# GpSimd's constants and weight splits cut into pieces behind VectorE's subtractions

**Trace summary.** The page is one execution under the profiler, slowest core; times in us unless marked ns, Lnnn a source line. Parts: engine busy times, 40 slices in busy tenths (PEclk is TensorE's granted clock), DMA queues, the critical chain, the costliest instruction groups (busy, mean ns, idle before and its releaser), DMA issues.

```text
span 1206.8 us, 16034 instructions
## 1 busy us (share of the span) xinstructions
PE 1131.4 (94%) x5356; PEld 842.3 (70%) x5356; DVE 869.5 (72%) x1546; ACT 684.4 (57%) x844; POOL 325.7 (27%) x226
## 2 busy tenths in 40 slices
PE   5899999999999999999999999999999989967767
PEld 3667777777777777777777777777777667644546
DVE  5777777666677777777766667777777766778878
ACT  3555565566656555565556655556556555455655
POOL 5532221332211111111111221112111234465531
PEclk9899999999999999999999999999999999979878
DMA  6000000000000000000000000000000000000001
GB/s 169 20 21 20 3 9 2 1 1 0 0 0 0 0 0 0 0 0 0 0 0 0 0 0 0 0 0 1 1 1 1 1 1 1 1 1 2 1 1 35
DMA packets 8974, 8.75 MB, mean 7 GB/s; under 512 B 3011, under 2 KB 7686, under 8 KB 8838
## 3 DMA queue, kind: packets, MB, share of 16 engines
q1 hardware_dynamic: 4758, 6.40, 1.7%
q10 hardware_dynamic: 4176, 1.84, 0.6%
HBM read 7.19 MB, written 1.05 MB: 7 GB/s over the span
## 4 chain that ended last, share of the span: by engine, by line
PE 81%; DVE 13%; ACT 2%; issue 2%; DMA 1%; POOL 0%; DVEq 0%; ACTq 0%
PE ps L1243 21%; PE ps L1245 21%; PE ps L1244 21%; PE ps L1271 10%; PE ps L1513 2%; DVE max_part L897 2%; DVE p_lo L912 2%; DVE x_centred L858 1%; DVE gmax L1143 1%; PE ps L1250 1%; DVE tile_stats L839 1%; DMA ctxT<-in_ctxT_dram 1%; DVE gsum L1150 1%; PE ps L1277 1%; ACT x_centred L553 1%
## 5 line engine op out<-in xcount | busy, mean ns | idle before, releaser
L592 ACT ACTIVATE p_hi<-ps 128x1024 fp32r<-128x1024 f32 x256 | 262.8, 1026 | 366.8 <-PE ps L1245 366.8
L897 DVE TENSOR_REDUCE max_part<-ps 128x1 f32<-128x512 f32 x512 | 337.0, 685 | 86.0 <-PE ps L1271 85.9
L471 POOL TENSOR_TENSOR p_lo<-p_full,p_hi 128x1024 fp32r<-128x1024 f32 x64 | 152.1, 2397 | 686.7 <-ACT p_full L598 686.7
L598 ACT ACTIVATE p_full<-ps 128x1024 f32<-128x1024 f32 x256 | 261.0, 1019 | 0.0
L912 DVE TENSOR_TENSOR p_lo<-p_full,p_hi 128x1024 fp32r<-128x1024 f32 x192 | 240.4, 1252 | 1.0
L1271 PE MATMUL ps<-ctxT_hi,q_hi 96*128 96x512 f32 x512 | 206.7, 413 | 9.7 <-DVE max_part L897 9.2
L1243 PE MATMUL ps<-q_hi,ctxT_hi 100*128 100x512 f32 x512 | 206.4, 403 | 0.9 <-DVE q_hi L907 0.9
L1243 PE MATMUL ps<-p_hi,ctx_hi 128*97 128x512 f32 x512 | 204.9, 400 | 0.6 <-DVE p_lo L912 0.6
L1245 PE MATMUL ps<-q_hi,ctxT_lo 100*128 100x512 f32 x512 | 202.7, 396 | 0.0
L1244 PE MATMUL ps<-q_lo,ctxT_hi 100*128 100x512 f32 x512 | 202.3, 395 | 0.0
L1245 PE MATMUL ps<-p_hi,ctx_lo 128*97 128x512 f32 x512 | 201.9, 394 | 0.0
(11 more groups left out here) (247 smaller groups left out, 1271.7 us busy)
## 6 DMA issues: line engine op xcount, KB each, us to landing
weight_stage<-in_w_dram SPq DMA_DIRECT2D x3, 576.0 KB, 3.4
x_tok<-in_x_dram ACTq DMA_DIRECT2D x4, 256.0 KB, 6.1
out_dram<-x_tok SPq DMA_DIRECT2D x4, 256.0 KB, 2.3
ctx_k<-in_ctx_dram ACTq DMA_DIRECT2D x1, 768.0 KB, 15.0
ctxT<-in_ctxT_dram SPq DMA_DIRECT2D x1, 768.0 KB, 9.4
wq0T<-in_wq_dram SPq DMA_DIRECT2D x1, 512.0 KB, 3.8
wo<-in_wo_dram SPq DMA_DIRECT2D x1, 512.0 KB, 11.2
wk0T<-in_wk_dram SPq DMA_DIRECT2D x1, 384.0 KB, 5.1
```

What stands on the lines that cost most here:

```text
L471: pool.tensor_tensor(p_lo[:, j % 4, :], p_f[:, j % 2, :], f32(p_hi[:, j % 4, :]), ALU.subtract).then_inc(pl_pool_done, 1)
L592: nc.scalar.activation(p_hi[:, j % 4, :], src, ACT.Exp, scale=SCORE0).then_inc(ph_done, 1)
L598: nc.scalar.activation(p_f[:, j % 2, :], src, ACT.Exp, scale=SCORE0).then_inc(pf_done, 1)
L897: nc.vector.reduce_max(mx_part[:, k // NC, k % NC:k % NC + 1], ps[:, max_bank(k, first), :], axis=AX).then_inc(mx_read, 1)
```

**Starting point.**

| | before |
|---|---|
| median of 3 runs (lowest, highest) | 1207.85 us (1207.14, 1209.04) |
| time of the profiled execution | 1208.53 us |
| its span | 1206.8 us |
| TensorE matmul busy | 1131.4 us (94%) |
| VectorE busy | 869.5 us (72%) |
| ScalarE busy | 684.4 us (57%) |
| GpSimd busy | 325.7 us (27%) |
| chain that ended last | PE 81%, DVE 13%, ACT 2%, issue 2% |
| granted TensorE clock, mean; from 50 to 55 us | 0.979; 0.66 |

**Reference program.**

```python
q = einsum('bnq,qi->bni', x, Wq); k = context @ Wk; v = context @ Wv      # 8 heads of 128
sim = einsum('hid,hjd->hij', q, k) * SCALE
mean = sim.mean(-1, keepdims=True)
sim = (sim - mean) * 1.5 + mean
out = einsum('hij,hjd->hid', softmax(sim), v)     # then Wout and a bias
...
a = silu(x @ w1) * (x @ w3); y = einsum(a, w2, c)          # 16 experts and a shared one
...
h = relu(out @ W1 + b1) @ W2 + b2                          # second layer
w_t = sign(w) * (abs(w) > 0.5 * mean(abs(w)))              # ternary weights of the last block
```

**Change tried.** GpSimd's later constants, weight splits and ternary weights become one generator that is cut into pieces; the three large weight arrays (1152 columns) are handled in two halves of 576. After each of VectorE's six subtractions of a unit (in units 0 to 7, until the pieces are used up) GpSimd waits for the semaphore of that subtraction and then does one piece. The constant `sel` is made last instead of first, and TensorE waits for it before the expert stage.

```diff
--- before.py
+++ after.py
@@ -245,7 +245,7 @@
         MX_FROM = [sum(MX_SLOTS[:s]) for s in range(PAIRS + 1)]
         CREDIT = 2
         LN_TURN = 3
-        C_REST = 6
+        C_REST = 5
 
         POOL_LOW = 2
 
@@ -421,8 +421,17 @@
             pool.wait_ge(A_hi_done, 1)
             link(pool.tensor_tensor(A_lo[:], A_full, f32(A_hi[:]), ALU.subtract))
 
-            def later_constants():
-
+            def inverse_root(k, n):
+
+                pool.wait_ge(ln_var, NC * (k - 1) + n + 1)
+                i = slice(n * TC, (n + 1) * TC)
+                pool.tensor_tensor(row_scale[:, i], row_var[:, i], powers[:, 0, :], ALU.pow).then_inc(ln_root, 1)
+                if k == 4:
+                    pool.tensor_tensor(row_rms[:, i], mean_var[:, i, 1], powers[:, 1, :], ALU.pow).then_inc(rms_root, 1)
+
+            def constants_and_weights():
+
+                half = FT * P // 2
                 pool.memset(half_mean[:], 0.5 / (P * FF)).then_inc(c_rest, 1)
                 pool.memset(ones_col[:], 1.0).then_inc(c_rest, 1)
                 link(pool.memset(mask16[:], 1.0))
@@ -430,48 +439,55 @@
                                         pattern=[[-HD, H1]], channel_multiplier=1))
                 pool.affine_select(out=mask16[:], in_=mask16[:], compare_op=ALU.is_ge, fill=0.0, base=HD - 1,
                                    pattern=[[HD, H1]], channel_multiplier=-1).then_inc(c_rest, 1)
+                yield
                 link(pool.memset(earlier[:], 1.0))
                 pool.affine_select(out=earlier[:], in_=earlier[:], compare_op=ALU.is_gt, fill=0.0, base=0,
                                    pattern=[[1, 4], [-1, 4]], channel_multiplier=0).then_inc(c_rest, 1)
+                yield
+                for k, (name, hi, lo) in enumerate(to_split):
+                    n = t[name].shape[1]
+                    parts = [slice(a, min(a + half, n)) for a in range(0, n, half)]
+                    pool.wait_ge(ld_stage, 16 * (k + 1))
+                    for part in parts:
+                        last = pool.tensor_copy(hi[:, part], stage[:, part])
+                        if part is parts[-1]:
+                            last.then_inc(w_split, 1)
+                        yield
+                    pool.wait_ge(w_split, 2 * k + 1)
+                    for part in parts:
+                        last = pool.tensor_tensor(lo[:, part], stage[:, part], f32(hi[:, part]), ALU.subtract)
+                        if part is parts[-1]:
+                            last.then_inc(w_split, 1)
+                        yield
+                for k in range(2):
+                    if k:
+                        pool.wait_ge(tern_done, k)
+                    pool.wait_ge(thr_done, 1)
+                    link(pool.tensor_scalar(neg_part[:], wt_raw[:, k, :], nthr[:, k:k + 1], None, ALU.is_lt))
+                    yield
+                    link(pool.tensor_scalar(wt_raw[:, k, :], wt_raw[:, k, :], thr[:, k:k + 1], None, ALU.is_gt))
+                    yield
+                    pool.tensor_tensor(wt[:, k, :], wt_raw[:, k, :], neg_part[:], ALU.subtract).then_inc(tern_done, 1)
+                    yield
                 for k, base in ((0, 0), (1, -2 * E)):
                     link(pool.memset(sel_parts[:, k], 1.0))
+                    yield
                     v = sel_parts[:, k].rearrange("e t (h f) -> e t h f", h=2)
                     link(pool.affine_select(out=v, in_=v, compare_op=ALU.is_equal, fill=0.0, base=base,
                                             pattern=[[-2, FT - 1], [-1, 2], [0, P // 2]], channel_multiplier=1))
-                pool.tensor_tensor(sel[:], sel_parts[:, 0], sel_parts[:, 1], ALU.add).then_inc(c_rest, 1)
-
-            def inverse_root(k, n):
-
-                pool.wait_ge(ln_var, NC * (k - 1) + n + 1)
-                i = slice(n * TC, (n + 1) * TC)
-                pool.tensor_tensor(row_scale[:, i], row_var[:, i], powers[:, 0, :], ALU.pow).then_inc(ln_root, 1)
-                if k == 4:
-                    pool.tensor_tensor(row_rms[:, i], mean_var[:, i, 1], powers[:, 1, :], ALU.pow).then_inc(rms_root, 1)
-
-            def split_weights(k):
-                name, hi, lo = to_split[k]
-                n = t[name].shape[1]
-                pool.wait_ge(ld_stage, 16 * (k + 1))
-                pool.tensor_copy(hi, stage[:, 0:n]).then_inc(w_split, 1)
-                pool.wait_ge(w_split, 2 * k + 1)
-                pool.tensor_tensor(lo, stage[:, 0:n], f32(hi), ALU.subtract).then_inc(w_split, 1)
-
-            def ternary_weights(k):
-
-                if k:
-                    pool.wait_ge(tern_done, k)
-                pool.wait_ge(thr_done, 1)
-                link(pool.tensor_scalar(neg_part[:], wt_raw[:, k, :], nthr[:, k:k + 1], None, ALU.is_lt))
-                link(pool.tensor_scalar(wt_raw[:, k, :], wt_raw[:, k, :], thr[:, k:k + 1], None, ALU.is_gt))
-                pool.tensor_tensor(wt[:, k, :], wt_raw[:, k, :], neg_part[:], ALU.subtract).then_inc(tern_done, 1)
-
+                    yield
+                pool.tensor_tensor(sel[:, 0:4], sel_parts[:, 0, 0:4], sel_parts[:, 1, 0:4], ALU.add)
+                yield
+                pool.tensor_tensor(sel[:, 4:8], sel_parts[:, 0, 4:8], sel_parts[:, 1, 4:8], ALU.add).then_inc(c_rest, 1)
+
+            pieces = constants_and_weights()
 
             def p_low(i, j):
                 pool.wait_ge(pf_done, i * PAIRS + j + 1)
                 pool.tensor_tensor(p_lo[:, j % 4, :], p_f[:, j % 2, :], f32(p_hi[:, j % 4, :]),
                                    ALU.subtract).then_inc(pl_pool_done, 1)
 
-            def pool_body(h, weights=None, first=False, last=False):
+            def pool_body(h, beside=False, first=False, last=False):
                 for qb in range(NC):
                     for j in range(POOL_LOW):
                         p_low(h * NC + qb, j)
@@ -489,18 +505,13 @@
                         pool.memset(coef2[:], 0.0).then_inc(route_zero, 1)
                     if qb == 2 and not last:
                         current_head(h + 1, (h + 1) * NC)
-                    if weights:
-                        weights[qb]()
-
-            def split_some(ks):
-                return lambda: [split_weights(k) for k in ks]
-
-            def constants_and_first_weights():
-                later_constants()
-                split_weights(0)
-
-            pool_body(0, weights=[constants_and_first_weights, split_some((1,)), split_some((2,)), split_some((3,))], first=True)
-            pool_body(1, weights=[split_some((4, 5)), split_some((6,)), lambda: ternary_weights(0), lambda: ternary_weights(1)])
+                    if beside:
+                        for j in range(POOL_LOW, PAIRS):
+                            pool.wait_ge(pl_done, (h * NC + qb) * (PAIRS - POOL_LOW) + j - POOL_LOW + 1)
+                            next(pieces, None)
+
+            pool_body(0, beside=True, first=True)
+            pool_body(1, beside=True)
             with pool.Fori(2, H0 - 1) as h:
                 pool_body(h)
             pool_body(H0 - 1, last=True)
@@ -1452,6 +1463,7 @@
                             coefs_turn(0)
                             coefs_turn(1)
                             pe.wait_ge(w_split, 2 * len(to_split))
+                            pe.wait_ge(c_rest, C_REST + 1)
                             pe.wait_ge(pf_done, NI * PAIRS)
                             hidden(0)
                         pe.wait_ge(ph_done, g + 1)
```

**Effect.** New time over old: 0.9926, so faster.

| | before | changed |
|---|---|---|
| median | 1208.24 us (1207.14 to 1209.04, 4 runs) | 1198.95 us (1198.66 to 1200.5, 4 runs) |
| span of the profiled execution | 1206.8 us | 1196.9 us |
| ratio, 95% interval | | 0.9926 [0.9909, 0.9944] |

(Here before has a fourth run, which moves its median from 1207.85.)

What follows compares the result with a forecast made beforehand. In units 0 to 3 TensorE waits for a busy VectorE, partly held by GpSimd; later units are TensorE-bound. Gains of 1.5, 1.5, 1.0, 1.0 and 0.5 (clock) make 5.5 us: 1207.85 becomes 1202.3 us, range 1199.3 to 1205.6.

Steps and rivals of the forecast that it cites:

- what bounds the first units: Units 0 to 3: TensorE idles 1.26, 1.77, 1.13 and 1.18 us while VectorE is busy, part of that time waiting.
- halves fit their gaps: Long GpSimd operations, halved to about 1.3 us from 2.67, normally fit the about 2.1 us before VectorE's next subtraction.
- the weight loads are not to blame: Weight-load traffic does not cause TensorE's idling: the stretch from 138 to 143 idles nearly as long at DMA share 0.05.
- unit 0 was forecast at 1.5 us plus 0.5 for the clock: Unit 0, where statistics also load VectorE: about 1.5 us gained, plus 0.5 for the clock dip to 0.66 beside it.
- the sum: Gains of units 0 to 3 and the clock dip together: 5.5 us off the path, 1207.85 becoming 1202.3.
- units 1 to 3 at 1.5, 1.0 and 1.0 us: Of TensorE's idle 1.77, 1.13 and 1.18 us in units 1 to 3, about 1.5, 1.0 and 1.0 go.
- VectorE's own extra work: Discount in the first units: with late copies, it keeps the rest of TensorE's idle time; no separate size given.
- copies that wait for their load: Copies awaiting their weight load start out of step and, with VectorE's extra work, keep the remaining idle time; no separate size.

**Why the prediction was right in kind and too small in size.**

**The main cause.** GpSimd's long operations stood where VectorE's subtractions and centrings (the layer norm's step that takes the mean from a row) of data in the on-chip memory SBUF fell due, and VectorE was kept out until they ended. Before the change five such operations of VectorE lost time in the first four of the attention's 32 units: 0.85 and 1.79 us in unit 0, then subtractions of 3.04, 2.52 and 3.13 us where 1.22 is normal. Placed right behind VectorE's subtraction, GpSimd's work held one subtraction, by 0.40 us at the end of unit 1, where it cost nothing. With the same pieces run back to back, not behind the subtractions, single operations were held again by 0.74, 0.39 and 1.16 us, unit 1 grew by exactly their sum, 2.29 us, and the kernel took 1201.77 us instead of 1198.95. Units 2 and 3 lost only 0.15 us by it together, so the wait for VectorE is not the whole cure: of the 4.49 us gained in units 1 to 3 the shorter pieces, spread over the units, gave 2.05 without it. The Trainium skill, page "SBUF — State Buffer", section "SBUF: two separate sides", calls the shared ports "an **exclusive lock**, not a bandwidth split", held for the whole instruction. The traces agree: the held subtractions ended 1.07 to 1.09 us after GpSimd's operation did, little less than the 1.22 us that one takes alone, whether GpSimd's had taken 1.17 us or 2.67.

**Right: what bounds the first units.** The prediction said that TensorE waits there for a VectorE that is itself waiting. TensorE's idle time ahead of the matmuls for the row maxima fell from 9.7 to 3.4 us.

**Right: halves fit their gaps, and the weight loads are not to blame.** Halves of 1.43 us (forecast 1.3) ended before VectorE's next operation on SBUF data, but for the one at the end of unit 1. With the pieces kept out of units 0 to 3 but for two small ones, those units were no shorter by more than 0.1 us together. With the arrays left whole, but behind VectorE's subtractions, only unit 1 grew, by 0.99 us. As for the loads, TensorE of the kernel before idled 1.13 us at a DMA share of 0.37 and 1.18 us at 0.05; in the changed kernel it idled 0.20 us at a share of 0.40.

**Wrong: unit 0 was forecast at 1.5 us plus 0.5 for the clock, and gave 4.37.** This is the term that put the sum out. Two readings failed. First, the idle time was taken from one 5 us window (1.26 us), but the stretch ran across the window's edge; the row of the matmul behind it shows 2.47 us, and the changed kernel starts that matmul 2.69 us earlier. Second, the clock was priced by guess. A mean of 0.66 over 5 us is 1.7 us of full-speed time lost, and the rows of the matmuls give 1.52. Together 2.69 and 1.52 are 4.21 us. That all of it hangs on the making of the constant sel, whose operations of 1024 columns stood in unit 0, was shown by moving sel alone: unit 0 fell from 34.24 to 29.87 us, and the clock stayed at 1.00 from 48 to 56 us.

**Mis-sized: units 1 to 3 at 1.5, 1.0 and 1.0 us.** They gave 1.84, 1.28 and 1.37. The prediction kept something back for VectorE's own extra work and for copies that wait for their load. In unit 1 the time that VectorE lost to GpSimd, 1.83 us, came back whole (1.84), in unit 2 1.30 lost gave 1.28; only in unit 3, which has the least of such extra work (a layer norm chunk in unit 1, the 1.21 us sum over the ternary weights in unit 2, four operations of 0.15 to 0.22 us in unit 3), 1.91 lost gave 1.37. So the extra work was no reason to take a discount; where it stood, the lost time counted in full. A copy that waited for its load and so started late cost nothing seen either: units 0 to 3 were no longer than with the pieces kept out, but for 0.1 us. What remains of units 0 to 2 above the later ones (29.87, 29.87, 28.89 against 28.09) doesn't come from the pieces, since keeping them out didn't shorten the units; that it is the extra work of VectorE, and of TensorE's turns for it, is argued only.

**Not forecast, and not the change's doing as far as shown: 1.15 us behind the attention.** In the kernel before and in the changed one TensorE idles 2.1 us in the expert stage for a layer norm chunk (2.08 and 2.09; the first row is of the kernel before).

```profile
961.75 0.63 PE L1250 MATMUL ps<-ident,x_centred 128*128 128x128 f32 x4 [2.08 <-DVE x_centred L858]
```

```profile
953.00 0.63 PE L1261 MATMUL ps<-ident,x_centred 128*128 128x128 f32 x4 [2.09 <-DVE x_centred L869]
```

Before, the clock fell to 0.50 behind it, changed it did not, and the stretch between the same two GpSimd subtractions took 6.87 us against 5.31. But the kernel with the pieces held back to unit 4 has the fall again (286.4 us behind the start of unit 31). What decides between fall and no fall, no run shows. So about 1.2 of the 9.9 us between the profiled spans, perhaps of the 9.3 in the medians too, is luck as far as known. Without it the changed kernel would take about 1200.1 us (an estimate, 1198.95 + 1.15), inside the range but still 2.2 us below the forecast. The range should have held some 1.5 us for that on its own.

**What to carry to other kernels.**

When a VectorE row has twice its usual duration, look at what GpSimd was running when it began and whether it ended a constant time after GpSimd: then GpSimd held it, the loss is the duration minus the normal one, and where VectorE is the engine that TensorE waits for, nearly all of it comes back. Place GpSimd's operations behind an event of VectorE and keep them shorter than the gap that follows; where they can't be placed, cutting them short already lets VectorE in between. Merely moving them moves the collision. Measure an idle stretch on the waiting instruction's row, not in a window, and price a clock fall by (1 - granted clock) times the stretch.

**What the runs showed of the hardware that was not expected.**

- A GpSimd memset and a VectorE subtraction ran side by side. With sel made in unit 4, a VectorE subtraction that came due at 161.67 ended at 163.08, 1.07 us after the select (160.84 to 162.01) that reads and writes SBUF, though a memset of 1024 columns ran from 162.07 to 163.03, and took its usual 0.96 us. The memset began second; whether one that begins first would hold VectorE, no run shows. The same section of the page "SBUF — State Buffer" of the Trainium skill says that an operation with two SBUF inputs meets only GpSimd operations that read SBUF; the trace agrees.
- GpSimd is held too: two GpSimd copies of 0.67 us each took 3.27 us together when they met VectorE's subtraction and centring, and a GpSimd subtraction of 0.46 us took 1.31.
- VectorE's reductions from PSUM are untouched: in the kernel before three of them took 1.97 us beside GpSimd's copy and subtraction (from 76.16 on), and 1.96 us with GpSimd idle (from 108.91 on).
- An idle time of the same length can leave TensorE's clock alone or not: 2.08 us before a fall to 0.50, 2.09 us without one.
